# Dense experts: the first weight product as three fp32r products, with both parts of the weights made one expert sooner than the product needs them

## The chip, the core and the metric

The kernel is one program on one core of a Trainium2 chip. The metric is device time in microseconds, the median of several runs. A core has TensorE (PE; its weight loads are listed apart, as PEld), VectorE (DVE), ScalarE (ACT), GpSimd (POOL) and SyncE (SP), which issues most DMAs here. Each runs its own instructions in order; they meet by semaphores.

## The reference

A small transformer: x of 16 x 56 tokens with 128 features goes through four layers, each a cross-attention over a context of 16 x 1500 rows and a feed-forward part. Three of the feed-forward parts are mixtures of 8 experts, computed densely: every expert is applied to all 896 tokens and weighted (a weight may be zero). Two of them belong to layer 0 (with biases), one to layer 2 (without):

```python
def _ffn(h, w1, b1, w2, b2):
    return jax.nn.gelu(h @ w1 + b1, approximate=False) @ w2 + b2

for e in range(E):                       # E = 8
    out = out + _ffn(h, w1[e], b1[e], w2[e], b2[e]) * cw[..., e:e + 1]
```

w1[e] is 128 x 512 and w2[e] 512 x 128, in fp32. The change touches `h @ w1[e]` alone.

## The kernel before

The program is a row of stages, each an `nc.Block` with code per engine and a barrier at its end. `stage_experts` (from L1756) runs three times. h stands transposed in `ht` (128 features x 896 tokens); the token axis has two halves of 448 (`HALF`), and DFF = 512 is cut into F = 4 blocks f of 128.

TensorE has two kinds of work for an expert. `up` (L1822) makes for each f two products of 448 columns (L1828) into one pair of PSUM banks; the pairs alternate with f, so block f+2 needs the bank pair of f. It waits for `gelu_done` ahead of each block: with a start value of 2, block f of expert e waits until all Gelus up to that of f-2 are done. `down` (L1832) waits for all four Gelus of its expert, then makes 32 products of 128 columns (L1838), 4 for each of 8 groups of 112 tokens. The order of TensorE is up(0), up(1), down(0), up(2), down(1), ..., up(7), down(6), down(7) (L1861). A period below is the stretch from the start of up(e+1) to the start of up(e+2); it holds up(e+1) and down(e).

ScalarE makes Gelu of a block (L1880, 128 x 896) from PSUM into `g`: four an expert, in the order of the experts. VectorE adds the down product, weighted, to `acc` (L1915); in layer 0 it also takes statistics of the context (`context_stats`, L1897) for a later stage, and at the start of the stage it copies the turned weights `cw_t` (L1889) and adds the second biases (L1892), on which up(0) waits. POOL does nothing here.

SP loads the weights. There are two buffers each for w1 and w2. At the start it loads experts 0 and 1, and in layer 0 two context tiles of 750 KB (L1791 to L1795). Its `step` for expert e (L1798) waits until up(e) is full and loads w1 of expert e+2 (L1805), then waits until down(e) is done and loads w2 of e+2 (L1807), and in layer 0 the next context tile (L1810). In layer 2 side rows for a later stage are loaded at the head of each step instead (L1802). All of these share one hardware queue, in order.

A value can be kept as two fp32r parts: a copy to fp32r (high) and the rest, value - high, again in fp32r (low). Other stages of the kernel do so, for instance at L649 and L759, with three products a tile at L554 to L556.

Of the kernel before, what the change touches and what calls it, by code (L numbers as in the profile page):

```python
# [17 lines left out]
F32 = mybir.dt.float32  # L18
F32R = mybir.dt.float32r
U32 = mybir.dt.uint32  # L20
ALU = mybir.AluOpType
ACT = mybir.ActivationFunctionType
# [5 lines left out]
TOK = B * S  # L28
# [69 lines left out]
def two(ap):  # L98

    return ap.rearrange("p (a c) -> p a c", a=2)  # L100
# [1655 lines left out]
def stage_experts(c, ht, acc, cw, w1, w2, b1=None, b2=None, early=(), stats_of=None):  # L1756
# [4 lines left out]
    with ExitStack() as st:  # L1761
        sb = alloc(c, st)
        w1s = [sb(f"w1_{j}", [D, DFF]) for j in range(2)]
        w2s = [sb(f"w2_{j}", [128, F, D]) for j in range(2)]
        g = sb("g", [128, 2, F, TOK])
        if b1 is not None:
            b1s = sb("b1", [128, E, F])
# [13 lines left out]
        with nc.Block() as block:  # L1781
            @block.sync
            def _(sp):
                c.clear_old(sp)

                def before():
                    if b1 is not None:
                        sp.dma_start(b1s[:], b1).then_inc(sg["biases"], DMA)
                        sp.dma_start(b2s[:], b2).then_inc(sg["biases"], DMA)
                    for j in range(2):  # L1790
                        sp.dma_start(w1s[j][:], w1[:, j, :]).then_inc(sg[f"w1_{j}"], DMA)  # L1791
                        sp.dma_start(w2s[j][:], w2[:, j, :, :]).then_inc(sg[f"w2_{j}"], DMA)
                    if stats_of is not None:
                        for e in range(2):
                            sp.dma_start(context[e][:], d["ctx"][stats_of + e].rearrange("(t p) d -> p t d", p=KT)).then_inc(  # L1795
                                sg[f"context_{e}"], DMA)

                def step(i, j, two_more, one_more):  # L1798
                    e = 2 * i + j
                    if stats_of is None:  # L1800
                        for into, of in early[len(early) * e // E:len(early) * (e + 1) // E]:
                            sp.dma_start(into, of).then_inc(sg["early_loaded"], DMA)  # L1802
                    if two_more:
                        sp.wait_ge(sg["up_full"], i * 8 + 4 * (j + 1))
                        sp.dma_start(w1s[j][:], w1[:, i * 2 + (j + 2), :]).then_inc(sg[f"w1_{j}"], DMA)  # L1805
                        sp.wait_ge(sg["down_full"], i * 2 + (j + 3))
                        sp.dma_start(w2s[j][:], w2[:, i * 2 + (j + 2), :, :]).then_inc(sg[f"w2_{j}"], DMA)  # L1807
                        if stats_of is not None:
                            sp.wait_ge(sg["stats"], e + 1)
                            sp.dma_start(context[j][:], d["ctx"][stats_of + e + 2].rearrange(  # L1810
                                "(t p) d -> p t d", p=KT)).then_inc(sg[f"context_{j}"], DMA)

                emit(sp, before, step)
                if stats_of is not None:
                    for into, of in early:
                        sp.dma_start(into, of).then_inc(sg["early_loaded"], DMA)
                if early:
                    sp.wait_ge(sg["early_loaded"], len(early) * DMA)

            @block.tensor  # L1820
            def _(pe):
                def up(i, j):  # L1822
                    pe.wait_ge(sg[f"w1_{j}"], i * DMA + DMA)
                    for f in range(F):
                        bank = UP + 2 * (f % 2)
                        pe.wait_ge(sg["gelu_done"], i * 8 + (4 * j + f + 1))
                        for a in range(2):
                            last = pe.matmul(ps[:, bank + a, 0:HALF], w1s[j][:, f * 128:(f + 1) * 128],  # L1828
                                             ht[:, a * HALF:(a + 1) * HALF], start=True, stop=True)
                        last.then_inc(sg["up_full"], 1)  # L1830

                def down(i, j):  # L1832
                    pe.wait_ge(sg[f"w2_{j}"], i * DMA + DMA)
                    pe.wait_ge(sg["combined"], i * 2 + (j + 1))
                    pe.wait_ge(sg["gelu_done"], i * 8 + (4 * (j + 1) + 2))
                    for t in range(PAIRS):
                        for f in range(F):
                            last = pe.matmul(ps[0:TP, DOWN + 2 * j + t // 4, (t % 4) * D:(t % 4 + 1) * D],  # L1838
                                             g[:, j, f, t * TP:(t + 1) * TP], w2s[j][:, f, :],
                                             start=(f == 0), stop=(f == F - 1))  # L1840
                    last.then_inc(sg["down_full"], 1)

                def before():
                    pe.sem_inc(sg["gelu_done"], 2)
                    pe.sem_inc(sg["combined"], 2)
                    pe.sem_inc(sg["down_full"], 2)
                    if b1 is not None:
                        for t in range(PAIRS):
                            last = pe.transpose(ps[0:E, t // 4, (t % 4) * TP:(t % 4 + 1) * TP], cw[:, :, t],
                                                c.ident[0:TP, 0:TP])  # L1850
                        last.then_inc(sg["cw_turned"], 1)
                        pe.wait_ge(sg["cw_t_ready"], 1)
                        pe.wait_ge(sg["biases"], 2 * DMA)
                        for t in range(PAIRS):
                            last = pe.matmul(ps[0:TP, 2 + t // 4, (t % 4) * D:(t % 4 + 1) * D], cw_t[:, t, :], b2s[:],
                                             start=True, stop=True)
                        last.then_inc(sg["b2_product"], 1)
                        pe.wait_ge(sg["b2_added"], 1)
                    up(0, 0)

                def step(i, j, two_more, one_more):  # L1861
                    if one_more:
                        up(i + j, 1 - j)
                    down(i, j)

                emit(pe, before, step)

            @block.scalar
            def _(act):
                def before():  # L1870
                    if b1 is not None:
                        act.wait_ge(sg["biases"], 2 * DMA)

                def step(i, j, two_more, one_more):
                    act.wait_ge(sg["down_full"], i * 2 + (j + 1))
                    for f in range(F):
                        act.wait_ge(sg["up_full"], i * 8 + (4 * j + f + 1))
                        src = halves(ps[:, UP + 2 * (f % 2):UP + 2 * (f % 2) + 2, :])
                        bias = b1s[:, i * 2 + j, f:f + 1] if b1 is not None else 0.0
                        act.activation(two(g[:, j, f, :]), src, ACT.Gelu, bias=bias).then_inc(sg["gelu_done"], 1)  # L1880

                emit(act, before, step)

            @block.vector
            def _(dve):
                def before():
                    if b1 is not None:
                        dve.wait_ge(sg["cw_turned"], 1)
                        dve.tensor_copy(cw_t[:].rearrange("e (a t) q -> e a (t q)", a=2), ps[0:E, 0:2, 0:HALF]).then_inc(  # L1889
                            sg["cw_t_ready"], 1)  # L1890
                        dve.wait_ge(sg["b2_product"], 1)
                        dve.tensor_tensor(acc[:].rearrange("p (a t) d -> p a (t d)", a=2),  # L1892
                                          acc[:].rearrange("p (a t) d -> p a (t d)", a=2), ps[0:TP, 2:4, :],
                                          ALU.add).then_inc(sg["b2_added"], 1)
                        dve.wait_ge(sg["b2_added"], 1)
# [13 lines left out]
                def step(i, j, two_more, one_more):  # L1909
                    if stats_of is not None:  # L1910
                        context_stats(i * 2 + j)
                    dve.wait_ge(sg["down_full"], i * 2 + (j + 3))
                    dve.wait_ge(sg["combined"], i * 2 + (j + 2))
                    for t in range(PAIRS):
                        last = dve.scalar_tensor_tensor(  # L1915
                            acc[:, t, :], ps[0:TP, DOWN + 2 * j + t // 4, (t % 4) * D:(t % 4 + 1) * D],
                            cw[:, i * 2 + j, t:t + 1], acc[:, t, :], ALU.mult, ALU.add)
                    last.then_inc(sg["combined"], 1)
# [725 lines left out]
```

## Time and profile before

| | us |
|---|---|
| median of 3 runs (3375.1 to 3378.96) | 3378.57 |
| the profiled execution's own time | 3363.95 |
| span of the profiled execution | 3362.1 |
| TensorE busy | 2842.1 (85%) |
| VectorE busy | 2196.0 (65%) |
| ScalarE busy | 1727.4 (51%) |
| GpSimd busy | 1133.1 (34%) |

The expert stages lie at about 784 to 902, 1063 to 1181 and 2165 to 2278 us of the span. A group of instructions gives its busy time, the mean of one, and what ended the idle time of its engine. One fp32 product shows as two MATMUL records. The duration of a TensorE record holds its run through the array, so the distance from start to start is what a product costs in a row of them. In the order of time, instructions of one kind that follow each other are merged into one line ("x16").

### The profile page before, as it was taken

The numbers are of one execution on the slowest core, as the hardware profiler recorded it, in microseconds if no ns is written. First come the engines' busy times: TensorE is split into PE (matmuls) and PEld (weight loads), VectorE is DVE, ScalarE is ACT, GpSimd is POOL, SyncE is SP. The second block draws the span as 40 slices with busy tenths as digits, with TensorE's granted clock in tenths as the row PEclk, the third lists the DMA queues.
The fourth block names the chain that finished last, engine by engine and source line by source line (L and its number), as shares of the span: only waits on it lengthen the run. The fifth ranks groups of instructions, "written<-read, shape, count | busy, mean of one in ns | idle before, by whom it ended". The sixth has DMA issues, their size and how long they took to land. (4 is left out here: it accounts for less than half of the span.)

```text
span 3362.1 us, 51475 instructions
## 1 busy us (share of the span) xinstructions
PE 2842.1 (85%) x17143; PEld 2275.0 (68%) x17143; DVE 2196.0 (65%) x5915; ACT 1727.4 (51%) x3702; POOL 1133.1 (34%) x743
## 2 busy tenths in 40 slices
PE   4888888497886959999999996398999999999376
PEld 2454545275655738999999995275888888887175
DVE  3666666353453457888888874416888888886864
ACT  1444444132232218788788873122777677775046
POOL 1576767320030002111111100003666767663052
PEclk9999989677876969999999998597999999999688
DMA  4434341002201440110011000244211121210085
GB/s 102 117 98 113 93 111 36 6 0 67 64 1 36 112 135 27 32 32 22 26 32 32 17 7 7 55 116 140 68 56 56 50 65 56 64 51 13 6 209 150
DMA packets 158549, 208.07 MB, mean 62 GB/s; under 512 B 24971, under 2 KB 126260, under 8 KB 157788
## 3 DMA queue, kind: packets, MB, share of 16 engines
q1 hardware_dynamic: 150108, 175.43, 18.9%
q0 software_dynamic: 8192, 29.48, 3.4%
q8 instruction: 137, 2.24, 0.3%
q14 instruction: 112, 0.92, 0.1%
HBM read 146.43 MB, written 16.06 MB: 48 GB/s over the span
## 5 line engine op out<-in xcount | busy, mean ns | idle before, releaser
L739 POOL TENSOR_TENSOR sb_shared<-sb_shared 112x500 f32<-112x500 f32 x384 | 504.2, 1350 | 624.0 <-DMA sb_shared<-mask 437.9
L772 DVE TENSOR_TENSOR sb_pt_lo<-ps,sb_pt_hi 125x448 fp32r<-125x448 f32 x800 | 495.5, 619 | 244.3 <-ACT sb_pt_hi L678 242.9
L678 ACT ACTIVATE sb_pt_hi<-ps 125x448 fp32r<-125x448 f32 x800 | 433.0, 541 | 282.3 <-PE ps L537 280.6
L525 PE MATMUL ps<-sb_ct_hi,sb_q_hi 128*112 128x500 f32 (+2 forms) x896 | 383.3, 428 | 14.1 <-DVE sb_part_max L786 7.4
L1237 POOL TENSOR_TENSOR sb_p_sum<-sb_p_sum,sb_p 125x896 f32<-125x896 f32 x160 | 335.3, 2096 | 72.0 <-ACT sb_p L1181 58.2
L1261 DVE TENSOR_REDUCE sb_part_max<-ps 112x1 f32<-112x500 f32 x384 | 244.8, 674 | 163.0 <-PE ps L1101 161.6
L719 POOL TENSOR_TENSOR sb_rows_in<-sb_rows_in,sb_gb 125x512 f32<-125x512 f32 x48 | 62.0, 1291 | 802.8 <-ACT sb_rows_in L669 802.8
L527 PE MATMUL ps<-sb_ct_lo,sb_q_hi 128*112 128x500 f32 (+2 forms) x896 | 326.4, 364 | 0.0
L526 PE MATMUL ps<-sb_ct_hi,sb_q_lo 128*112 128x500 f32 (+2 forms) x896 | 326.4, 364 | 0.0
L1181 ACT ACTIVATE sb_p<-ps 125x896 f32<-125x896 f32 x192 | 176.0, 917 | 245.0 <-PE ps L1076 238.6
L554 PE MATMUL ps<-sb_pt_hi,sb_cn_hi 125*128 125x448 f32 x800 | 296.7, 371 | 0.3 <-DVE sb_pt_lo L772 0.3
L684 ACT ACTIVATE sb_shared<-sb_shared,sb_less_max 112x500 f32<-112x500 f32 x384 | 271.2, 706 | 49.1 <-DVE sb_less_max L791 49.1
L555 PE MATMUL ps<-sb_pt_hi,sb_cn_lo 125*128 125x448 f32 x800 | 292.4, 366 | 0.0
L556 PE MATMUL ps<-sb_pt_lo,sb_cn_hi 125*128 125x448 f32 x800 | 292.4, 366 | 0.0
L684 ACT ACTIVATE sb_p<-sb_p,sb_less_max 112x500 f32<-112x500 f32 (+1 forms) x384 | 277.4, 722 | 24.1 <-DVE sb_less_max L791 24.1
L786 DVE CUSTOM_DVE_ANT_0 sb_p<-ps,sb_zeros 112x390 f32<-112x390 f32 (+1 forms) x512 | 276.1, 553 | 2.9 <-PE ps L527 2.9
L537 PEld LDWEIGHTS ps<-sb_ident,sb_shared 112*125 112x125 f32 x1536 | 222.5, 189 | 63.2 <-issue 39.8
L537 PEld LDWEIGHTS ps<-sb_ident,sb_p 112*125 112x125 f32 x1664 | 239.3, 188 | 28.1 <-ACT sb_p L684 7.8
L786 DVE CUSTOM_DVE_ANT_0 sb_shared<-ps,sb_shared 112x500 f32<-112x500 f32 x384 | 255.8, 666 | 3.7 <-PE ps L527 3.5
L537 PE MATMUL ps<-sb_ident,sb_shared 112*125 112x112 f32 x1536 | 229.4, 272 | 26.5 <-DVE sb_pt_lo L772 23.7
L537 PE MATMUL ps<-sb_ident,sb_p 112*125 112x112 f32 x1664 | 245.1, 269 | 1.2 <-ACT sb_p L684 0.8
L1101 PE MATMUL ps<-sb_keys,sb_queries 96*112 96x500 f32 x384 | 166.6, 499 | 37.3 <-DVE sb_part_max L1261 32.3
(347 smaller groups left out, 5603.2 us busy)
## 6 DMA issues: line engine op xcount, KB each, us to landing
sb_keys<-sb_k_high SPq DMA_DIRECT2D x128, 187.5 KB, 3.8
sb_q_lo<-qk SPq DMA_DIRECT2D x32, 448.0 KB, 3.3
sb_w<-f_w SPq DMA_DIRECT2D x48, 256.0 KB, 3.9
sb_ct<-ctxT SPq DMA_DIRECT2D x16, 750.0 KB
sb_keys<-sb_k_low SPq DMA_DIRECT2D x64, 187.5 KB, 4.0
sb_context<-ctx SPq DMA_DIRECT2D x16, 750.0 KB
sb_rows_in<-ctx SPq DMA_DIRECT2D x16, 750.0 KB
sb_shared<-ctxT SPq DMA_DIRECT2D x16, 750.0 KB, 4.1
```

What stands on the lines that cost most here:

```text
L525: pe.matmul(out, q_hi[j][:, rows], ct_hi[j][:, k0:k0 + kn], start=True, stop=False)
L526: pe.matmul(out, q_lo[j][:, rows], ct_hi[j][:, k0:k0 + kn], start=False, stop=False)
L527: pe.matmul(out, q_hi[j][:, rows], ct_lo[j][:, k0:k0 + kn], start=False, stop=True).then_inc(sg["scored"], 1)
L537: last = pe.transpose(ps[0:KT, TURN_BANK + s % 2, r * TP:(r + 1) * TP], p[slot_of(g, r)][:, k * KT:(k + 1) * KT], c.ident[0:TP, 0:TP])
L554: pe.matmul(out, cn_hi[j][:, k, :], pt_hi[b][:], start=(k == 0), stop=False)
L555: pe.matmul(out, cn_lo[j][:, k, :], pt_hi[b][:], start=False, stop=False)
L678: act.activation(pt_hi[b][:], ps[0:KT, TURN_BANK + s % 2, 0:QW], ACT.Copy).then_inc(sg["pt_high"], 1)
L684: act.activation(p[u][:, k0:k1], p[u][:, k0:k1], ACT.Exp, bias=less_max[:, u:u + 1], accum_out=part_sum[:, g % 2, r, j:j + 1]).then_inc(sg ...
L739: pool.tensor_tensor(p[slot_of(g, r)][:, k0:k1], side_rows[:, hp, k0:k1], mask_rows[:, k0:k1], ALU.add).then_inc(sg["biased"], 1)
L772: dve.tensor_tensor(pt_lo[b][:], ps[0:KT, TURN_BANK + s % 2, 0:QW], pt_hi[b][:].bitcast(F32), ALU.subtract).then_inc(sg["pt_low"], 1)
L786: dve.tensor_tensor_reduce(p[u][:, k0:k0 + kn], ps[0:TP, SCORE_BANK + q % SCORE_BANKS, 0:kn], added, scale, -3.0e38, ALU.add, ALU.max, par ...
L1237: pool.tensor_tensor(total[:], first[:], p[s % P_BUFS][:], ALU.add).then_inc(sg["summed"], 1)
```

## The change

On ScalarE, `high(e)` copies w1 of expert e to fp32r (`w1_hi`, two buffers), after its load has landed and after up(e-2) has read the buffer. On VectorE, `low(e)` makes `w1_lo` from the raw weights and `w1_hi`. `ht` is cut in two parts in the same way, once a stage. high(0), high(1), low(0) and low(1) stand at the start of the stage, high(e+2) and low(e+2) in step e: on ScalarE behind the Gelus of expert e, on VectorE ahead of the accumulation of expert e. Each product of `up` becomes hi x hi, lo x hi and hi x lo into the same bank. `up` waits for `w1_low` in place of the load, and SP's load of w1 of expert e+2 waits for low(e) in place of up(e).

```diff
+        w1_hi = [sb(f"w1_hi{j}", [D, DFF], F32R) for j in range(2)]
+        w1_lo = [sb(f"w1_lo{j}", [D, DFF], F32R) for j in range(2)]
+        ht_hi = sb("ht_hi", [D, TOK], F32R)
+        ht_lo = sb("ht_lo", [D, TOK], F32R)
...
                     if two_more:
-                        sp.wait_ge(sg["up_full"], i * 8 + 4 * (j + 1))
+                        sp.wait_ge(sg["w1_low"], i * 2 + j + 1)
                         sp.dma_start(w1s[j][:], w1[:, i * 2 + (j + 2), :]).then_inc(sg[f"w1_{j}"], DMA)
...
                 def up(i, j):
-                    pe.wait_ge(sg[f"w1_{j}"], i * DMA + DMA)
+                    pe.wait_ge(sg["ht_low"], 1)
+                    pe.wait_ge(sg["w1_low"], 2 * i + j + 1)
                     for f in range(F):
                         bank = UP + 2 * (f % 2)
                         pe.wait_ge(sg["gelu_done"], i * 8 + (4 * j + f + 1))
                         for a in range(2):
-                            last = pe.matmul(ps[:, bank + a, 0:HALF], w1s[j][:, f * 128:(f + 1) * 128],
-                                             ht[:, a * HALF:(a + 1) * HALF], start=True, stop=True)
+                            out, rows, cols = ps[:, bank + a, 0:HALF], slice(f * 128, (f + 1) * 128), slice(a * HALF, (a + 1) * HALF)
+                            pe.matmul(out, w1_hi[j][:, rows], ht_hi[:, cols], start=True, stop=False)
+                            pe.matmul(out, w1_lo[j][:, rows], ht_hi[:, cols], start=False, stop=False)
+                            last = pe.matmul(out, w1_hi[j][:, rows], ht_lo[:, cols], start=False, stop=True)
                         last.then_inc(sg["up_full"], 1)
...
             @block.scalar
             def _(act):
+                def high(e):
+
+                    act.wait_ge(sg[f"w1_{e % 2}"], (e // 2 + 1) * DMA)
+                    if e >= 2:
+                        act.wait_ge(sg["up_full"], F * (e - 1))
+                    act.activation(w1_hi[e % 2][:], w1s[e % 2][:], ACT.Copy).then_inc(sg["w1_high"], 1)
+
                 def before():
+                    act.activation(ht_hi[:], ht[:], ACT.Copy).then_inc(sg["ht_high"], 1)
+                    high(0)
+                    high(1)
...
                         act.activation(two(g[:, j, f, :]), src, ACT.Gelu, bias=bias).then_inc(sg["gelu_done"], 1)
+                    if two_more:
+                        high(2 * i + j + 2)
...
             @block.vector
             def _(dve):
+                def low(e):
+
+                    dve.wait_ge(sg["w1_high"], e + 1)
+                    dve.tensor_tensor(w1_lo[e % 2][:], w1s[e % 2][:], w1_hi[e % 2][:].bitcast(F32),
+                                      ALU.subtract).then_inc(sg["w1_low"], 1)
+
                 def before():
+                    dve.wait_ge(sg["ht_high"], 1)
+                    dve.tensor_tensor(ht_lo[:], ht[:], ht_hi[:].bitcast(F32), ALU.subtract).then_inc(sg["ht_low"], 1)
+                    low(0)
+                    low(1)
                     if b1 is not None:
...
                 def step(i, j, two_more, one_more):
                     if stats_of is not None:
                         context_stats(i * 2 + j)
+                    if two_more:
+                        low(2 * i + j + 2)
                     dve.wait_ge(sg["down_full"], i * 2 + (j + 3))
```

The order of ScalarE in the first expert stage, before and now (sb_g is the Gelu's output, sb_w_0 and sb_w_1 the two buffers of raw weights, `up_full`, `down_full` and `w1_0` the semaphores):

```order
-L1880 ACTIVATE sb_g<-ps,sb_b 128x896 [waits s9_experts_biases]
-L1880 ACTIVATE sb_g<-ps,sb_b 128x896 [waits s9_experts_up_full] x3
-L1880 ACTIVATE sb_g<-ps,sb_b 128x896 [waits s9_experts_up_full,s9_experts_down_full]
...
+L1885 ACTIVATE sb_ht_hi<-sb_zt 128x896
+L1882 ACTIVATE sb_w_hi<-sb_w_0 128x512 [waits s9_experts_w1_0]
+L1882 ACTIVATE sb_w_hi<-sb_w_1 128x512 [waits s9_experts_w1_1]
+L1897 ACT_TABLE_LOAD [waits s9_experts_up_full,s9_experts_down_full]
+L1897 ACTIVATE sb_g<-ps,sb_b 128x896 [waits s9_experts_biases]
+L1897 ACTIVATE sb_g<-ps,sb_b 128x896 [waits s9_experts_up_full] x3
+L1882 ACTIVATE sb_w_hi<-sb_w_0 128x512 [waits s9_experts_up_full,s9_experts_w1_0]
+L1897 ACTIVATE sb_g<-ps,sb_b 128x896 [waits s9_experts_up_full,s9_experts_down_full]
+L1897 ACTIVATE sb_g<-ps,sb_b 128x896 [waits s9_experts_up_full] x3
```

Between the four Gelus of one expert and the four of the next there is now a copy that waits for the load of the weights of the expert after that.

The order of VectorE at the start of the same stage (sb_cw_t are the turned expert weights, sb_r the accumulator with the second biases):

```order
-L1889 COPY sb_cw_t<-ps 8x896
-L1892 TENSOR_TENSOR sb_r<-sb_r,ps 112x1024
...
+L1913 TENSOR_TENSOR sb_ht_lo<-sb_zt,sb_ht_hi 128x896
+L1908 TENSOR_TENSOR sb_w_lo<-sb_w_0,sb_w_hi 128x512
+L1908 TENSOR_TENSOR sb_w_lo<-sb_w_1,sb_w_hi 128x512
+L1918 COPY sb_cw_t<-ps 8x896
+L1921 TENSOR_TENSOR sb_r<-sb_r,ps 112x1024
```

Three subtractions now stand ahead of the copy for which the bias product on TensorE waits.

## Rows read from the trace of the kernel before

**Rows 1.** The page, busy time of each engine
```profile
PE 2842.1 (85%) x17143; PEld 2275.0 (68%) x17143; DVE 2196.0 (65%) x5915; ACT 1727.4 (51%) x3702; POOL 1133.1 (34%) x743
```

**Rows 2.** Groups of 780 to 912 us: busy, mean ns, idle before
```profile
L1828 PE MATMUL ps<-sb_zt,sb_w 128*128 128x448 f32 x128 | 51.3, 556 | 2.1 <-DVE sb_r L1892 1.3 <-ACT sb_g L1880 0.8
L1880 ACT ACTIVATE sb_g<-ps,sb_b 128x896 f32<-128x896 f32 x32 | 32.1, 1007 | 57.3 <-PE ps L1828 57.3
```

**Rows 3.** Order of time, 838 to 856 us: start, duration, instruction
```profile
840.34 6.18 PE L1828 MATMUL ps<-sb_zt,sb_w 128*128 128x448 f32 x16
...
841.29 7.07 SPq L1805 DMA_DIRECT2D sb_w<-f_w  x1
...
842.11 1.01 ACT L1880 ACTIVATE sb_g<-ps,sb_b 128x896 f32<-128x896 f32 x1 [7.54 <-PE ps L1828]
...
846.36 7.15 PE L1838 MATMUL ps<-sb_w,sb_g 128*112 128x128 f32 x64
...
853.35 3.17 PE L1828 MATMUL ps<-sb_zt,sb_w 128*128 128x448 f32 x8
```

**Rows 4.** Loads of L1805, issue to landing, 780:905 and then 1050:1180 us
```profile
DMA to landing us min/median/max: 6.1/10.8/11.4
...
DMA to landing us min/median/max: 4.8/10.7/11.5
```

**Rows 5.** Layer 2: order of time, then landings of two w1 loads (last number)
```profile
2190.22 6.18 PE L1828 MATMUL ps<-sb_zt,sb_w 128*128 128x448 f32 x16
...
2191.72 0.43 SPq L1805 DMA_DIRECT2D sb_w<-f_w  x1
2191.98 0.92 ACT L1880 ACTIVATE sb_g<-ps 128x896 f32<-128x896 f32 x1 [7.63 <-PE ps L1828]
...
2203.22 6.18 PE L1828 MATMUL ps<-sb_zt,sb_w 128*128 128x448 f32 x16
...
2204.28 0.43 SPq L1805 DMA_DIRECT2D sb_w<-f_w  x1
...
sb_w<-f_w SPq DMA_DIRECT2D x1, 256.0 KB, 7.6
...
sb_w<-f_w SPq DMA_DIRECT2D x1, 256.0 KB, 5.8
```

**Rows 6.** fp32r products and parts elsewhere, order of time, 2520 to 2524 us
```profile
2521.13 0.37 PE L554 MATMUL ps<-sb_pt_hi,sb_cn_hi 125*128 125x448 f32 x1
...
2521.33 0.61 ACT L649 ACTIVATE sb_ct_hi<-sb_shared 128x500 fp32r<-128x500 f32 x1
2521.34 0.36 PE L555 MATMUL ps<-sb_pt_hi,sb_cn_lo 125*128 125x448 f32 x1
...
2523.17 0.67 DVE L759 TENSOR_TENSOR sb_ct_lo<-sb_shared,sb_ct_hi 128x500 fp32r<-128x500 f32 x1
```

**Rows 7.** Stretches: length, PE, PEld, DVE, ACT, POOL busy, granted clock, DMA, GB/s
```profile
899.50:901.50 2.00, 0.00 (x1) 0.00 (x0) 1.96 (x8) 0.00 (x0) 0.00 (x0) 1.00 0.00 0
902.00:909.50 7.50, 0.00 (x0) 0.00 (x0) 7.03 (x28) 1.48 (x2) 0.00 (x0) 0.50 0.06 16
...
1240.00:1246.00 6.00, 5.59 (x8) 2.70 (x9) 4.35 (x8) 0.00 (x0) 0.00 (x0) 0.50 1.06 353
...
2168.50:2171.00 2.50, 2.44 (x4) 1.22 (x5) 0.00 (x0) 0.00 (x0) 0.00 (x0) 0.50 0.86 274
```

**Rows 8.** Start of the first expert stage: order of time, and w1(1)'s landing
```profile
786.00 0.43 SPq L1791 DMA_DIRECT2D sb_w<-f_w  x1
786.21 1.08 DVE L1889 COPY sb_cw_t<-ps 8x896 f32<-8x896 f32 x1 [2.46 <-PE ps L1849]
...
792.41 4.99 PE L1828 MATMUL ps<-sb_zt,sb_w 128*128 128x448 f32 x8 [1.31 <-DVE sb_r L1892]
...
798.23 9.29 PE L1828 MATMUL ps<-sb_zt,sb_w 128*128 128x448 f32 x24 [0.83 <-ACT sb_g L1880]
...
sb_w<-f_w SPq DMA_DIRECT2D x1, 256.0 KB, 4.0
```

## The prediction

> **What bounds the kernel now.** I read the page first: TensorE is busy for 85% of the span [rows 1]. The change touches only the three expert stages (layer 0 twice, near 784 and 1064 us, and layer 2 near 2165 us), so I went on to the groups of one stage, then to its order of time. In the groups of the first stage [rows 2] the reader is to see that Gelu on ScalarE fills 32.1 us of some 115, and that its idle time ends at TensorE (57.3 us): TensorE sets the pace. The order of time shows one period [rows 3]. up of one expert starts at 840.34 and 853.35, thus 13.0 us apart; between them 8 fp32 products of 448 columns (16 records, 6.0 us, 0.746 each) and down (from 846.36, 7.0 us). The first Gelu starts 1.77 us after up does, and takes 1.01. A period has no idle TensorE in it. SP issues the load of the first weights for two experts on at 841.29, 0.95 us after the period begins, since SP stood in front of the second weights until down of the expert before was done; and it lands late: 10.8 us later (median of six) in one stage, 10.7 in the other [rows 4], behind 750 KB of context in the same queue. Nobody waits for that today: it lands at 11.7 of 13.0 us, and is wanted at 13.0. In layer 2, where side rows stand ahead, the issue is at 1.50 and 1.06 us after the period's start and the landing 7.6 and 5.8 us later [rows 5], in turns (once 7.9).
>
> **The change, part by part.**
> *Products.* Each fp32 product becomes three fp32r ones. Such products of 448 columns start 0.21 us apart where they follow each other [rows 6], so three cost 0.62 us in place of 0.746, and a block f (two halves) 1.24 in place of 1.49. Two blocks share no bank with the next two, but block f+2 waits for Gelu of f: 1.24 + 0.3 from product to Gelu + 1.01 + 0.1 = 2.65 us for two blocks, 1.32 each at worst. So up of an expert whose Gelus are free takes about 5.1 us, 0.9 less. The Trainium skill (TensorE: Matmul & The Clock Gate, Back-to-back issue gap) gives columns / 2.4 GHz + 2.5 ns, 189 ns for 448 columns; by that the sum would be some 4 us lower, an estimate. The row's 0.21 us is what I use.
>
> *Parts of the weights.* high is a copy of 128x512 on ScalarE, by the nearest row (500 columns) 0.61 us, and low a subtraction on VectorE, 0.67 us [rows 6]. low lies beside other work: it stands ahead of the accumulation, which waits for down anyway. Were that cover gone, it would cost 0.67 a period.
>
> *Where high stands.* This decides. On ScalarE high(e+2) stands behind the Gelus of expert e and ahead of those of e+1. It waits for the load of w1(e+2). The Gelus of e+1 belong to the up that runs at the start of the period in which that load is only being issued. SP's own new wait (low of e, long done) does not delay or speed the load: its issue still stands behind down of e-1. So in the period ScalarE stands still until the load has landed. TensorE makes blocks 0 and 1 (2.5 us), then has no bank, as block 2 waits for Gelu 0; down waits for all four Gelus of e+1 only later, but stands behind up in TensorE's order. This holds for e = 1 to 5, five periods a stage, 15 in all.
>
> A blocked period of layer 0, from its start: load landed 0.95 + 10.8 = 11.75; high 0.05 + 0.62; Gelu 0 1.01 + 0.08: block 2 starts at 13.5. Blocks 2 and 3: 2.5. down: 7.0. That is 23.0 at full clock. But TensorE has then been idle for 11 us. After an end of work at 899.5 the granted clock was still 1.0 until 901.5 and 0.5 from 902 [rows 7]; once work resumed it stayed at 0.5 (1.2 of 2.4 GHz) for 6 us in one place (1240 to 1246) and for 2.5 to 3 in another (from 2168.5) [rows 7]. Half of that time is lost: 1.5 to 3.2 us; the other restarts of the trace lie between, more of them near the long one, so I take 5 us, and lose 2.5. The period becomes 25.5, which is 12.5 more than 13.0: 5 x 12.5 = 62.5. The second stage with 10.7: 62.0. Layer 2: the load lands on average at 1.3 + 6.9 = 8.2 us (three of 7.6 or more, two of 5.8), + 0.67 + 0.92 (Gelu without bias) + 0.08, block 2 at 9.9 after 7 us of idle time, + 2.5 + 2.5 + 7.0 = 21.9, 8.9 more: 44.3. Sum of the blocked periods: **168.8 us**.
>
> *Start of the stage.* On VectorE low(0) and low(1) stand ahead of the copy of cw_t, which now starts at 786.21 [rows 8]. high(1) needs w1(1), issued at 786.00 and landed 4.0 us later; + 0.62 + 0.67: cw_t's copy starts near 791.4, 5.2 later, and TensorE's bias product and up(0) (792.41) behind it. The two blocks of up(0) ahead of the first Gelu are cheaper (about 0.5), and up(0) and up(1) run 0.25 us a block faster (6 blocks from 798.23 on: -1.5), but high(2) delays the Gelus of up(1) by its 0.62, or until w1(2) has landed, up to 1.5. Sum: +4 us in each stage of layer 0. Layer 2 has no biases: up(0) waits 1.3 us longer for high and low, and gains that back in up(0) and up(1): 0. ht_high and ht_low (a copy and a subtraction of 128x896, once a stage) lie in the wait for w1.
>
> *The last up* of each stage, up(7), has no high ahead of its Gelus: -0.9 x 3 = -2.6. down(7) does not change.
>
> **Sum:** 168.8 + 8 - 2.6 = **+174 us**. The profiled execution took 3363.95 us, and would take 3538. The median of the runs is 3378.57, 0.43% above it, and what is measured is such a median: 3378.6 + 174 = **3552 us**, 5% slower. No part of the rest of the program is touched.
>
> **Bounds of what the trace does not show.** The lost clock: none (-37 us over 15 periods) if TensorE kept 2.4 GHz; spells of 3 us -15, spells of 6.5 us +11. The landing: with periods twice as long nothing else is in the queue, and it is the same three transfers; the longest landings lie 0.6 and 0.8 us above the medians [rows 4] (the shortest ones are the first loads of a stage, which have less ahead of them), so +-12 over 15 periods. high could cost 0.5 or 0.9 us each: -2 to +4. The start of a stage: 0 to +7 each, +-7.
>
> **The rivals.**
> *A. Faster.* The loads come before ScalarE asks for them. Then no period is blocked and only the price of the products is left: 0.9 us in 18 periods, -16, and the start +3 in each stage of layer 0: 3369 by the median, 0.3% less. The point from which it decides is the landing: it would have to be about 3 us into the period, ahead of Gelu 0 being due, 1.8 us after up starts [rows 3]. For it: w1 of the half is free early, since high and low copy it. Against it: the issue itself is at 0.95 or more and the landing is 5.8 to 11 us behind it [rows 4, 5]. The Trainium skill (same page, engine queue depths) says ScalarE's queue is strictly first in, first out; by that no Gelu passes a waiting high. No row here shows an instruction passing another. 3 in 100.
> *B. Blocked, but the clock stays high.* 174 - 37 = +137: 3516. Against it: the clock was at 0.5 from 902, under 3 us after work ended [rows 7], and every stall here lasts 6 us or more. 7 in 100.
> *C. Blocked for more.* Once stalled, the Gelus also shift the second weights or the context loads so that the next load lands later, 2 us a period: +30, 3582. The context load waits for the statistics of expert e (VectorE, which has little else to do then), so I see no path. 6 in 100.
> *D. The change does nothing that is measured:* the saved products and the stalls cancel, if only the first one or two periods are blocked: within 7 us of 3379. 2 in 100.
> My forecast has the rest, 82 in 100.
>
> **How the numbers follow.** The time is that of the forecast, 3552. Its own unknowns (clock -15 to +11, landing +-12, start +-7) are independent and give about +-20. To take in part of B and C the range is 3516 to 3584. A measurement tells about 0.2% (7 us) from no change: faster 0.02 (A, whose 10 us lie near that bound), same 0.03 (the rest of A, and D), slower 0.95.
>
> **What would show it.** In the profile after: Gelu groups whose idle time ends at the copy of w1, itself ended by the DMA, over 100 us in all; up of experts 2 to 6 cut in two, with idle TensorE of some 11 us (layer 0) and 7 us (layer 2) between block 1 and block 2; fp32r products 0.21 us apart in unblocked stretches and the granted clock at 0.5 behind each stall; periods of 25 and 22 us; cw_t's copy 5 us later. The prediction is wrong if the period stays near 12 to 13 us, or if w1's load lands less than 3 us into it.

## The result and the profile after

The changed kernel takes 3532.28 us in the median of four runs (3528.27 to 3553.82), against 3376.84 (3372.90 to 3378.96): a ratio of 1.0475, 95% interval 1.0431 to 1.0519. It is slower by 145 to 175 us.

The page shows a TensorE that does little more and waits more (where it was 2842.1 us in a span of 3362.1 [rows 1]):

```profile
span 3533.0 us, 51945 instructions
...
PE 2855.8 (81%) x17335; PEld 2343.5 (66%) x17335; DVE 2217.7 (63%) x5942; ACT 1742.9 (49%) x3729; POOL 1134.1 (32%) x743
```

The order of time of one period in the first stage, from the end of down(0) on (start, duration, instruction, and in brackets idle time and what ended it). It answers to [rows 3]:

```profile
824.97 0.45 PE L1834 MATMUL ps<-sb_ht_hi,sb_w_hi 128*128 128x448 f32 x1
...
825.24 0.35 SPq L1811 DMA_DIRECT2D sb_w<-f_w  x1
825.25 2.16 DVE L1946 SCALAR_TENSOR_TENSOR sb_r<-ps,sb_cw,sb_r 112x128 f32<-112x128 f32 x8 [9.99 <-PE ps L1845]
825.64 0.33 SPq L1814 DMA_DIRECT2D sb_context<-ctx  x1
826.01 6.62 SPq L1809 DMA_DIRECT2D sb_w<-f_w  x1
...
827.27 0.37 PE L1836 MATMUL ps<-sb_ht_lo,sb_w_hi 128*128 128x448 f32 x1
...
836.39 0.63 ACT L1882 ACTIVATE sb_w_hi<-sb_w 128x512 fp32r<-128x512 f32 x1 [17.12 <-DMA sb_w<-f_w]
836.93 1.89 ACT L1897 ACTIVATE sb_g<-ps,sb_b 128x896 f32<-128x896 f32 x2
837.05 0.69 DVE L1908 TENSOR_TENSOR sb_w_lo<-sb_w,sb_w_hi 128x512 fp32r<-128x512 f32 x1 [6.38 <-ACT sb_w_hi L1882]
837.97 0.74 PE L1834 MATMUL ps<-sb_ht_hi,sb_w_hi 128*128 128x448 f32 x1 [10.33 <-ACT sb_g L1897]
...
850.00 0.45 PE L1834 MATMUL ps<-sb_ht_hi,sb_w_hi 128*128 128x448 f32 x1
...
850.28 1.90 DVE L1946 SCALAR_TENSOR_TENSOR sb_r<-ps,sb_cw,sb_r 112x128 f32<-112x128 f32 x7 [12.54 <-PE ps L1845]
```

The chain can be read off. SP issues w1(3) at 826.01, behind down(0). ScalarE has stood at high(3) for 17.12 us when the load lands, 10.4 us after its issue. Only then come the Gelus of expert 2, whose blocks 0 and 1 TensorE had made by 827.6; block 2 starts at 837.97, after 10.33 us of idle time. The next accumulation, and so the next period, comes 25.0 us after the last, not 13.0.

Over the whole program, who waited for whom (us, times, longest; the idle time of ScalarE counts from its last Gelu on, so it is longer than what was lost):

```profile
ACT sb_w_hi L1882 <- DMA sb_w<-f_w: 262.4, 21, 18.5
```

and for the first product of each block (L1834), its engine's idle time:

```profile
  ACT sb_g L1897: 297.1, 43
```

The clock, in two stalls and behind one (columns as in [rows 7]): between 828.0 and 837.5 there is no matmul and the mean granted clock is 0.60; in the 6 us of dense work from 838.0 on it is 0.53.

```profile
828.00:837.50 9.50, 0.00 (x0) 0.00 (x0) 3.09 (x22) 1.11 (x2) 0.00 (x0) 0.60 0.34 108
838.00:844.00 6.00, 6.00 (x21) 5.50 (x22) 0.00 (x0) 2.83 (x3) 0.00 (x0) 0.53 0.00 0
853.00:863.00 10.00, 0.00 (x0) 0.00 (x0) 3.09 (x23) 1.07 (x2) 0.00 (x0) 0.71 0.33 103
```

For all kernels below I took the same stretches from the order of time of the profiled execution: the **start** (from the last instruction that makes cw to the first accumulation, which is the end of down(0)), the six **periods** (from accumulation to accumulation; the first five are those in which up of experts 2 to 6 runs) and the whole **stage** (to the last accumulation).

| us | start | the six periods | stage |
|---|---|---|---|
| before, layer 0, first | 31.1 | 13.0 each | 116.1 |
| before, layer 0, second | 31.1 | 13.0 each | 116.1 |
| before, layer 2 | 26.0 | 13.0 each | 111.0 |
| changed, layer 0, first | 35.2 | 25.0, 24.8, 24.1, 26.0, 24.8, 12.1 | 178.9 |
| changed, layer 0, second | 34.5 | 25.7, 24.9, 26.4, 24.7, 24.4, 12.1 | 179.7 |
| changed, layer 2 | 25.7 | 22.4, 20.5, 21.3, 19.6, 21.3, 12.0 | 149.8 |

The three stages together took 343.1 us and take 508.3: +165.2. The rest of the program, which the change does not touch, took 3362.1 - 343.1 = 3019 us before and 3025 here. Over the thirteen profiled executions of this study that rest lies between 3019 and 3041 us, so a difference of a few us between kernels is to be read from the stages, not from one time.

### The profile page after: what moved, and what is told of

Same layout as the page of the kernel before. It is cut to its first block and busy times, and to the rows that moved or that the text cites. A ratio compares the mean times of both kernels' runs of the same rounds, so it can differ in the third digit from the quotient of the medians.

```text
span 3533.0 us, 51945 instructions
## 1 busy us (share of the span) xinstructions
PE 2855.8 (81%) x17335; PEld 2343.5 (66%) x17335; DVE 2217.7 (63%) x5942; ACT 1742.9 (49%) x3729; POOL 1134.1 (32%) x743
## 5 line engine op out<-in xcount | busy, mean ns | idle before, releaser
L1834 PE MATMUL ps<-sb_ht_hi,sb_w_hi 128*128 128x448 f32 x192 | 90.2, 470 | 152.5 <-ACT sb_g L1897 144.0
```

## The experiments

Each is one edit of the changed kernel, unless it says otherwise. Diffs are against the changed kernel.

**1. high_later: high behind the next Gelus.**

```diff
-                    if two_more:
-                        high(2 * i + j + 2)
+                    if one_more and 2 * i + j >= 1:
+                        high(2 * i + j + 1)
```

> Only ScalarE's order differs from the changed kernel: high(e+2) stands behind the Gelus of expert e+1, not ahead of them; the load, its wait and all products stay. Theory (the Gelus of e+1 stand behind a copy that waits for a load which is only issued in the same period): periods fall from 24 to 26 us (layer 0) to about 13.2, since the load lands at 11.5 us of the period and high and low (1.3 us) then end about 1 us after up would start, and from 19.6 to 22.4 us (layer 2) to about 12.1; in all about 3384 us (before + 0 to +10). Rival (the slowdown is the work of making the parts and of the fp32r products, wherever it stands): no change, about 3530. Rival (it is SP's new wait for low): no change either.

Measured: 3371.45 us, ratio to before 1.0002 (0.9989 to 1.0015). One line of ScalarE's order gives back all that was lost. Periods in the first stage 12.2 to 13.3 us, in layer 2 12.0. In the second stage two were 15.2 and 14.9. The order of time there shows a load that came late:

```profile
1122.82 9.32 SPq L1809 DMA_DIRECT2D sb_w<-f_w  x1
...
1136.03 0.63 ACT L1882 ACTIVATE sb_w_hi<-sb_w 128x512 fp32r<-128x512 f32 x1 [7.87 <-DMA sb_w<-f_w]
1136.69 0.69 DVE L1908 TENSOR_TENSOR sb_w_lo<-sb_w,sb_w_hi 128x512 fp32r<-128x512 f32 x1 [9.19 <-ACT sb_w_hi L1882]
```

It landed 13.2 us after its issue, and the next up would have wanted the parts 12.1 us into the period (the length of one that nothing delays, below). The 14.9 us behind it are the clock: from 1137 to 1146 us its mean was 0.66. Most other periods of layer 0 took 12.5 or 12.6, since the parts were ready only then: with the load where it is, high just in time has no slack. Both rivals are out.

**2. load_sooner: the load a period sooner, high where the change put it.** (The load of w1(2) goes into SP's `before`, behind the context tiles.)

```diff
-                        sp.wait_ge(sg["w1_low"], i * 2 + j + 1)
-                        sp.dma_start(w1s[j][:], w1[:, i * 2 + (j + 2), :]).then_inc(sg[f"w1_{j}"], DMA)
+                        if e + 3 < E:
+                            sp.wait_ge(sg["w1_low"], e + 2)
+                            sp.dma_start(w1s[1 - j][:], w1[:, e + 3, :]).then_inc(sg[f"w1_{1 - j}"], DMA)
```

> Only SP's order differs from the changed kernel: the load of w1 of expert e+3 is issued ahead of the wait for down of e (its raw buffer is free, since low(e+1) is made a period before), a period sooner. ScalarE's order stays. Theory: the load has landed when high asks for it or lands before the next Gelu is due, so no period is blocked: about 12.1 us each, in all before + 7 (starts of stages) - 16 = about 3368. Rival (the place of high on ScalarE costs by itself, whatever the load): periods stay above 20 us, about 3500. Rival (the load takes as long to land as the period lasts wherever it is issued, and ScalarE meets it again): 13 to 16 us, 3390 to 3430.

Measured: 3358.84 us, ratio 0.9965 (0.9949 to 0.9982); the periods are 12.07 us in layer 0 (one of 13.0) and 11.97 in layer 2, starts 35.3, 34.6 and 25.9, stages 334.4 us together, 8.8 below before. The order of time shows that high still waits for its load, 4.6 to 7.7 us in layer 0 and 0.5 to 3.2 in layer 2, but at a time when no Gelu is due. In the first period of layer 0 the next Gelu comes 1.18 us after the copy:

```profile
830.73 0.63 ACT L1885 ACTIVATE sb_w_hi<-sb_w 128x512 fp32r<-128x512 f32 x1 [5.45 <-DMA sb_w<-f_w]
832.53 2.17 ACT L1900 ACTIVATE sb_g<-ps,sb_b 128x896 f32<-128x896 f32 x2 [1.18 <-PE ps L1839]
```

So the early making of the parts needs the early load, and the place of high costs nothing once the load lands before the next Gelu is due. The one period of 13.0 us is the one in which the load landed later, 13.0 us after its issue and 1.7 us into the period, when the Gelu was due. I gave 3368; of the 9 us between, nearly 8 are that these runs of the kernel before have a median of 3370.9 us, not 3378.6.

**3. products_alone: no parts for experts 2 to 7.**

```diff
-                    pe.wait_ge(sg["w1_low"], 2 * i + j + 1)
+                    pe.wait_ge(sg["w1_low"], j + 1)
+                    pe.wait_ge(sg[f"w1_{j}"], i * DMA + DMA)
...
-                    if two_more:
-                        high(2 * i + j + 2)
...
-                    if two_more:
-                        low(2 * i + j + 2)
```

(and SP waits for `up_full` again).

> The changed kernel without high and low of experts 2 to 7 (their parts are never made: these experts use the first weights of experts 0 and 1; the loads go on and TensorE waits for them as before). Theory: periods of 12.1 us in all three stages, 0.9 below 13.0, and starts as in the changed kernel (+3 to +4 in layer 0, 0 in layer 2): before - 16 + 7 = about 3368. Rival (three fp32r products are no faster than one of fp32, or dearer once each loads its own weights): 13 us or more, 3384 and above.

Measured: 3360.16 us, ratio 0.9972 (0.9959 to 0.9986); periods 12.04 to 12.16 us in layer 0, but for one of 13.0 and one of 13.1, and 11.97 in layer 2. The products by themselves save 0.9 us a period, as the change wanted. The starts of layer 0 stay at 34.3, so the parts of experts 2 to 7 do not make them long; nor do the products, since with the old ones they are longer still (fp32_products, below).

**4. clock_held, and 5. clock_held_full: TensorE kept at work in the stall.**

```diff
+                        again = (7 if b1 is not None else 4) if f == 1 and 2 <= 2 * i + j <= 6 else 0
+                        for _ in range(1 + again):
```

around the products of a block; in the second kernel 8, and `6 - j` in layer 2.

> The changed kernel with block 1 of up of experts 2 to 6 made again 7 times (layer 0) or 4 times (layer 2) into the same banks with the same values, while TensorE would stand idle; nobody waits for it longer than for the load. Theory (half clock behind each stall costs 2.5 us a period): the granted clock stays at 1.0, periods are 22 to 23 us in layer 0 and 18 to 19 in layer 2, 37 us less than the changed kernel, about 3495. Rival (the clock has no part, the price is the landing alone): the same as the changed kernel, 3532, or more.

Measured: 3528.06 us, ratio 1.0455 (1.0411 to 1.0499), hardly below the changed kernel's. By the number alone the rival would stand, but the clock was held in some periods only: the filling was too short. Periods of layer 0 in which the clock stayed at 1.0 were 22.6 to 23.3 us, the others 24.3 to 25.8; in layer 2 they were 18.1 and 18.4, the others 22 to 23, where 3.4 to 4.5 us of idle time were left behind it.

> As clock_held, with more of the filling: block 1 is made again 8 times (layer 0) and 5 or 6 times (layer 2), so that under 1 us of idle time is left behind it. In clock_held 2 to 3 us were left, the granted clock still fell in several of the 15 periods, and only those in which it stayed at 1.0 were 23.1 and 18.4 us long. Theory (the half clock is 2 to 2.5 us of each blocked period): all periods 23 us in layer 0 and 18.4 or 20 in layer 2, some 28 to 35 us less than the changed kernel over the three stages (excess over 13 us a period of 126 to 133 in place of 161). Rival (the landing of the load alone sets the period; TensorE's filling or its clock changes nothing): excess stays at 150 to 160 us.

Measured: 3511.45 us, ratio 1.0404 (1.0372 to 1.0435). In the stretch that answers to the one above the granted clock is 1.00 throughout:

```profile
828.00:838.00 10.00, 10.00 (x67) 9.53 (x66) 5.39 (x32) 0.00 (x0) 0.00 (x0) 1.00 0.21 62
838.00:845.00 7.00, 5.97 (x30) 5.21 (x29) 0.69 (x1) 1.74 (x3) 0.00 (x0) 1.00 0.31 98
```

The five periods of the first stage are 22.7 to 23.1 us (mean 22.9; 24.9 in the changed kernel), those of the second 22.8 to 23.2 but for one, those of layer 2 18.0 to 20.4 (mean 19.4 against 21.0). So holding the clock gives back 2.0 us a period in layer 0 and 1.6 in layer 2. The same price can be read without the landings, from the start of block 2 to the start of the next up:

```profile
844.84 0.47 PE L1836 MATMUL ps<-sb_ht_hi,sb_w_hi 128*128 128x448 f32 x1 [1.03 <-ACT sb_g L1899]
...
854.27 0.45 PE L1836 MATMUL ps<-sb_ht_hi,sb_w_hi 128*128 128x448 f32 x1
```

That is 9.4 us here, as in each period with the clock at 1.0. In the changed kernel it is 12.0 in the period shown (837.97 to 850.00), 11.6 in the mean of the ten of layer 0 and 11.4 in that of layer 2: the half clock cost 2.2 and 1.9 us a period, 31 in all. Over the 15 periods the sum above 13.0 each is 136 us in place of 161. I had said 126 to 133; the odd period took 28.0, 5 us more than its neighbours. Its load landed late, and the filling then ended too early:

```profile
1209.11 9.37 SPq L1809 DMA_DIRECT2D sb_w<-f_w  x1
1222.87 0.63 ACT L1884 ACTIVATE sb_w_hi<-sb_w 128x512 fp32r<-128x512 f32 x1 [20.48 <-DMA sb_w<-f_w]
...
1224.45 0.74 PE L1836 MATMUL ps<-sb_ht_hi,sb_w_hi 128*128 128x448 f32 x1 [3.96 <-ACT sb_g L1899]
```

Of what the stalls cost, about a fifth is the clock behind them (31 of 161 us); the rest is the landing.

**6. fp32_products: the parts made, the old products.**

```diff
-                            pe.matmul(out, w1_hi[j][:, rows], ht_hi[:, cols], start=True, stop=False)
-                            pe.matmul(out, w1_lo[j][:, rows], ht_hi[:, cols], start=False, stop=False)
-                            last = pe.matmul(out, w1_hi[j][:, rows], ht_lo[:, cols], start=False, stop=True)
+                            last = pe.matmul(ps[:, bank + a, 0:HALF], w1s[j][:, f * 128:(f + 1) * 128],
+                                             ht[:, a * HALF:(a + 1) * HALF], start=True, stop=True)
```

(and SP waits for `w1_low` and `up_full`).

> The changed kernel with the fp32 product of the kernel before in place of the three fp32r ones; the parts are still made, in the same places, with the same waits (and SP's load also waits for up of e again, which is always done by then). Theory (the blocked Gelus are the price, the products only save): periods 0.5 us longer than in the changed kernel where blocked (blocks 2 and 3 in 3.0 us, not 2.5; blocks 0 and 1 lie in the stall), 13.0 in the last one; about 10 to 15 us above the changed kernel, 3540 to 3547. Rival (the slowdown is that of the fp32r products): close to the kernel before, under 3400.

Measured: 3573.06 us, ratio 1.0594 (1.0562 to 1.0627), 41 above the changed kernel. The rival is out: with the old products the kernel is slower still. My number missed: 27 of the 41 us lie in the stages. The five blocked periods cost 13.6 us more in sum over the three stages (I had 7.5), the last ones 2.9, and the starts 10.5 (37.8, 39.0 and 29.0 us), which I had left out. SP's wait for up(0) is not "always done": w1(2) is issued behind it in layer 2, at 2333.53, and ScalarE meets high(2) before it has landed:

```profile
2333.53 0.33 SPq L1810 DMA_DIRECT2D sb_w<-f_w  x1
2336.19 0.63 ACT L1881 ACTIVATE sb_w_hi<-sb_w 128x512 fp32r<-128x512 f32 x1 [1.79 <-DMA sb_w<-f_w]
```

The other 14 us lie outside the stages or in the scatter of the runs.

**7. w1_first: in layer 0, w1 ahead of the context tile in the queue.**

```diff
+                    if stats_of is not None and 1 <= e <= E - 2:
+                        context_load(e - 1)
                     if two_more:
                         sp.wait_ge(sg["down_full"], i * 2 + (j + 3))
                         sp.dma_start(w2s[j][:], w2[:, i * 2 + (j + 2), :, :]).then_inc(sg[f"w2_{j}"], DMA)
-                        if stats_of is not None:
-                            sp.wait_ge(sg["stats"], e + 1)
-                            sp.dma_start(context[j][:], d["ctx"][stats_of + e + 2].rearrange(
-                                "(t p) d -> p t d", p=KT)).then_inc(sg[f"context_{j}"], DMA)
...
```

(`context_load` holds the lines taken out.)

> Only SP's order differs from the changed kernel: in layer 0 the next context tile (750 KB) is loaded behind w1 of expert e+2, not ahead of it; both still stand behind down of e-1. Theory (the price of a period is the landing of that load, as late as the queue ahead of it makes it): the load lands at 4.5 to 5 us of the period in place of 11.4, block 2 starts at about 6.5, periods of layer 0 are 16 us, or up to 18.5 where the clock still falls in the 4 us of idle time, in place of 24 to 26; layer 2 as it was: 64 to 90 us less than the changed kernel, 3442 to 3468. Rival (a fixed price of the copy between the Gelus, or of SP's wait): no change, 3532.

Measured: 3461.25 us, ratio 1.0270 (1.0234 to 1.0307), 71 below the changed kernel; periods of layer 0 15.0 to 18.7 us, of layer 2 as they were. The load is issued 0.65 us after up starts and ScalarE has it 4.3 us later:

```profile
819.00 0.43 SPq L1809 DMA_DIRECT2D sb_w<-f_w  x1
...
823.33 0.63 ACT L1886 ACTIVATE sb_w_hi<-sb_w 128x512 fp32r<-128x512 f32 x1 [10.70 <-DMA sb_w<-f_w]
...
824.91 0.74 PE L1838 MATMUL ps<-sb_ht_hi,sb_w_hi 128*128 128x448 f32 x1 [3.90 <-ACT sb_g L1901]
```

In the mean of layer 0 high starts 7.1 us sooner than in the changed kernel and a period is 7.7 us shorter. From the start of high to the next accumulation it takes 12.7 to 14.1 us here (11.3 in the one period in which the clock stayed at 1.0) and 12.8 to 14.1 in the changed kernel: the price moves with the landing, and the copy has no fixed price.

**8. high_on_vector: high of experts 2 to 7 on VectorE.**

```diff
+                def high_here(e):
+                    dve.wait_ge(sg[f"w1_{e % 2}"], (e // 2 + 1) * DMA)
+                    dve.wait_ge(sg["up_full"], F * (e - 1))
+                    dve.tensor_copy(w1_hi[e % 2][:], w1s[e % 2][:]).then_inc(sg["w1_high"], 1)
...
                     if two_more:
+                        high_here(2 * i + j + 2)
                         low(2 * i + j + 2)
```

(ScalarE's `high(2 * i + j + 2)` is gone.)

> The changed kernel with high(e+2) of experts 2 to 7 made on VectorE, directly ahead of low(e+2), with the same waits; SP's order and the late load stay as in the changed kernel. Theory (the price is not the wait for the load as such but that the Gelus stand behind it on ScalarE): VectorE has only the accumulation behind that wait, which is due no sooner than the end of down, so the periods fall to 12.5 to 13.5 us (parts ready 12.8 us into the period, wanted at 12.1) in layer 0 and 12.0 in layer 2, in all within 10 us of the kernel before. Rival (TensorE waits for the parts themselves, wherever they are made): periods of 20 us or more.

Measured: 3372.08 us, ratio 1.0003 (0.9985 to 1.0020); periods 12.4 to 12.9 us in layer 0, 12.0 in layer 2. The same wait for the same late load, with only the accumulation behind it, costs 0.5 us a period and not 12 (784 to 900 us; us, times, longest):

```profile
DVE sb_w_hi L1906 <- DMA sb_w<-f_w: 35.4, 6, 6.2
```

**9. sooner_and_start, 10. sooner_later, 11. all_three: towards a better version.** The first is load_sooner with VectorE's copy of cw_t ahead of low(0) and low(1):

```diff
-                    low(0)
-                    low(1)
                     if b1 is not None:
                         dve.wait_ge(sg["cw_turned"], 1)
...
+                    low(0)
+                    low(1)
+                    if b1 is not None:
                         dve.wait_ge(sg["b2_product"], 1)
```

> load_sooner with one more edit: at the start of a stage of layer 0, VectorE copies cw_t ahead of low(0) and low(1), which stand ahead of the second biases then. Theory (the start costs 3.5 to 4 us a stage only since the bias product waits behind low(1)): starts of 30 us or less in place of 34.6 to 35.3 in the two stages of layer 0 (31.1 before), nothing in layer 2; 7 to 9 us less than load_sooner, about 3351, 0.6% under the kernel before. Rival (the start is late since up(0) needs both parts, wherever the copy of cw_t stands): no change to load_sooner.

Measured: 3370.38 us, ratio 0.9990 (0.9972 to 1.0009). A miss: starts of 37.2 and 37.0 us, longer than before the edit. The order of time says why. up(0) does start sooner (9.8 us after cw, against 14.4 in load_sooner), but then:

```profile
818.13 1.01 ACT L1900 ACTIVATE sb_g<-ps,sb_b 128x896 f32<-128x896 f32 x1 [0.21 <-PE ps L1839]
...
824.15 0.63 ACT L1885 ACTIVATE sb_w_hi<-sb_w 128x512 fp32r<-128x512 f32 x1 [5.00 <-DMA sb_w<-f_w]
...
825.73 0.74 PE L1837 MATMUL ps<-sb_ht_hi,sb_w_hi 128*128 128x448 f32 x1 [4.95 <-ACT sb_g L1900]
```

high(2) stands ahead of the Gelus of expert 1, and w1(2) stands in the queue behind two context tiles and lands at a time that no engine moves. The later start had hidden that; the sooner one ran into it, and paid the half clock too. So the two edits that follow:

> sooner_and_start with high(e+2) behind the Gelus of e+1. In sooner_and_start the start of a layer 0 stage was 37 us, not 30: high(2) stood ahead of the Gelus of expert 1 and w1(2) landed only 23 us after the stage began, behind two context tiles, so TensorE stood idle for 5 us. Theory (that is the same mechanism once more): starts of about 30 us (31.1 before), periods of 12.07 and 11.97, so stages of 109.5, 109.5 and 104.7 us against 116.1, 116.1 and 111.0: 19.5 us less than before, 0.994 of it. Rival (the start is bound by the loads whatever stands where): starts of 34 to 37, 0.997 to 0.999.

> all_three without the edit at the start of VectorE: low(0) and low(1) stand ahead of the copy of cw_t, as in the changed kernel. Theory: starts of about 34 us, since up(0) is 5 us late, and periods as in all_three: 8 us more than all_three over the two stages of layer 0. Rival (once high stands late, the place of cw_t's copy costs nothing): as all_three.

Measured: all_three 3346.75 us, ratio 0.9917 (0.9898 to 0.9936), faster than the kernel before by 0.8%; starts 29.3, 29.6 and 25.7, all periods 12.1 or 12.0, stages 322.4 us against 343.1, 20.7 less, where I had 19.5 (the medians differ by 26.5). Its start in layer 0:

```profile
786.40 1.08 DVE L1919 COPY sb_cw_t<-ps 8x896 f32<-8x896 f32 x1
...
792.81 0.74 PE L1837 MATMUL ps<-sb_ht_hi,sb_w_hi 128*128 128x448 f32 x1 [1.53 <-DVE sb_r L1925]
...
807.14 0.63 ACT L1885 ACTIVATE sb_w_hi<-sb_w 128x512 fp32r<-128x512 f32 x1 [0.19 <-DMA sb_w<-f_w]
```

high(2) now stands behind the Gelus of expert 1 and waits 0.19 us. sooner_later: 3363.49 us, ratio 0.9967 (0.9944 to 0.9990), starts 34.6 and 34.9, stages 332.8: 10.3 more than all_three, where I had 8 (by the medians 16.7, as the rest of its span was the longest of all). The place of cw_t's copy costs 5 us a stage of layer 0, once nothing else hides it.

Stages and the rest, all kernels (us of the profiled execution):

| | three stages | against before | rest of the span |
|---|---|---|---|
| before | 343.1 | | 3019 |
| changed | 508.3 | +165.2 | 3025 |
| high_later | 344.2 | +1.1 | 3019 |
| load_sooner | 334.4 | -8.8 | 3021 |
| products_alone | 333.9 | -9.3 | 3022 |
| clock_held | 496.6 | +153.5 | 3034 |
| clock_held_full | 483.7 | +140.5 | 3036 |
| fp32_products | 535.2 | +192.1 | 3032 |
| w1_first | 432.0 | +88.8 | 3022 |
| high_on_vector | 339.0 | -4.1 | 3020 |
| sooner_and_start | 337.9 | -5.3 | 3037 |
| sooner_later | 332.8 | -10.4 | 3041 |
| all_three | 322.4 | -20.7 | 3024 |

## Why the prediction came out as it did

The mechanism was right and the size somewhat too large: +174 us forecast, +155 between the medians (145 to 175 by the interval), +165 in the stages of the profiled execution.

- *Where high stands decides.* Shown from three sides: the wait stays but the Gelus go ahead of it (high_later), or another engine has it (high_on_vector), or the load lands before the next Gelu is due (load_sooner). In each the 12 us of a period of layer 0 and the 8 of layer 2 are gone, save where a load landed late.
- *The blocked periods, 168.8 us forecast, 160.8 measured.* This term was mis-sized, and most of it by the half clock: 15 x 2.5 = 37.5 us forecast, 31.3 measured. Block 2 started where I had it in layer 0 (13.5 us after up, mean of ten; the loads landed after 10.85 us in the mean) and 0.25 us sooner in layer 2 (9.65, not 9.9). The periods are 25.1 us in the mean of layer 0 (25.5 and 25.4 forecast) and 21.0 in layer 2 (21.9).
- *The clock.* It fell to 0.5 in all 15 stalls (rival B is out). It was back at 1.0 between 3.3 and 6.1 us after block 2 started, 4.5 in the mean, where I took 5, and a little less than half of that was lost: 2.2 and 1.9 us a period, not 2.5.
- *Products:* 0.9 us a period, as forecast (12.1 and 12.0 us in the last period of the stages; products_alone).
- *The starts:* +4.1, +3.5 and -0.3 against +4, +4 and 0. That the size fits does not make the account whole: I put it down to VectorE's order, with high(2) as a small addition. sooner_and_start shows the two in parallel: taking the first away alone gains nothing, nor does taking the second away alone (sooner_later, 34.6 and 34.9); both together gain 5 to 6 us a stage against load_sooner (all_three).
- *Rival A* (the load comes before it is asked for) is false here; nor is it true of load_sooner, where ScalarE still waits, at no cost. *Rival C* (later loads by a shift of the others) does not show: the loads of layer 0 behind a context tile landed after 10.85 us in the mean, 10.9 before. *Rival D* (only the first periods blocked) is out too: five are blocked in each stage.
- *From 3552 to 3532.* Of these 20 us, 9 are the terms above (174 against 165 in the stages). The other 11 lie outside the stages: the median of before is 3376.8, not the 3378.6 to which I added (2 us), and the medians differ by 10 less than the stages do. The rest of the program scatters by 22 us between profiled executions, and the changed kernel's four times by 26, and more than that the runs do not tell of this part.

## What to carry to other kernels

An operation made ahead of its need belongs behind the work that is due first on its engine, or its input must be made ahead too: "one expert sooner" moved the wait for a load from the end of a period, 1.3 us after it lands, to a place ahead of the Gelu that is due 1.8 us after the period's start, and TensorE stood idle for 10 to 12 us (layer 0). Before moving a step ahead, look up when its input lands in the order of time, and what stands behind it on an engine that runs in order. Where two causes hold one stretch in parallel, taking one away may gain nothing, and may cost (2 us a stage in sooner_and_start).

## What the runs showed of the hardware

- A load of 256 KB behind the same 750 KB landed 10.4 to 12.3 us after its issue, but in four kernels one took 13.0 to 13.7 us (high_later, load_sooner, clock_held_full, fp32_products), with SP's issue itself held for 9.0 to 9.4 us, where about 7 is usual. Each time it was the load of the third period in the second stage, which in 12 of the 13 kernels took the longest of its stage's (11.5 us in the kernel before). Why was not tried. A schedule that is just in time for the median pays for it (15.2 us in place of 12.5).
- The granted clock stayed at 1.0 (2.4 GHz) for 2.3 to 4.8 us after TensorE fell idle, and was at 0.5 (1.2 GHz) for 3.3 to 6.1 us after work resumed, in 15 like stalls of the changed kernel.
- VectorE turned 128x512 into fp32r in 0.43 us, where ScalarE takes 0.63:

```profile
829.14 0.43 DVE L1906 CAST sb_w_hi<-sb_w 128x512 fp32r<-128x512 f32 x1 [6.23 <-DMA sb_w<-f_w]
```

- The first 600 us of the program, alike in all kernels, had a mean granted clock of 0.94 in the kernel before and 0.89 in sooner_and_start, and cw of the first stage was ready at 783.5 and 800.0 us: most of the 18 us by which the rest of the span differs between these two. What sets the clock there was not tried.
